# A macaron block (RWKV feed-forward, decayed linear attention, feed-forward): x of the second group loaded second in the queue, and the engines' steps reordered

## What was changed

SyncE's list of loads takes x of the second group (`load_x(1)`, 256 KB) directly behind the first half of x of the first group, ahead of the weights `fk` and `fr` of 256 KB each. The lists of steps of TensorE, ScalarE, VectorE and GpSimd are written anew; some steps change their engine (`square:0a` goes from ScalarE to VectorE, `w_low:k` from VectorE to GpSimd, `w_low:v` stays on GpSimd but later). Every step still computes the same. Of the moves by SyncE, `k_move:1` goes ahead of `y_move:0`.

```diff
--- before.py
+++ after.py
@@ -30,56 +30,57 @@
 
 
 PE_ORDER = """
-warm:12 turn:0 warm:8 ffn_k:0a ffn_k:0b turn:1 ffn_r:0 ffn_v:0a ffn_v:0b turn:2 ffn_k:1 ffn_r:1 ffn_v:1 b_turn:0
-turn:3 q:0 k:0 q:1 v:0 ffn_k:2 k:1 v:1 g:0 g:1 ffn_r:2 ffn_v:2 scores:0 ffn_k:3 ffn_r:3 q:2 k:2 g:2 scores:1 numer:0
-state:0 ffn_v:3 k:3 q:3 v:2 g:3 v:3 scores:2 numer:1 state:1 q:4 v:4 k:4 scores:3 numer:2 state:2 k:5 project:0 q:5
-project:1 numer:3 state:3 scores:4 q:6 g:4 k:6 q:7 v:5 project:2 k:7 numer:4 scores:5 state:4 turn:4 project:3 g:5
-g:6 numer:5 scores:6 state:5 v:6 g:7 turn:5 numer:6 scores:7 state:6 v:7 project:4 ffn_k:4 y_turn:6 project:5 numer:7
-project:6 y_turn:7 ffn_r:4 turn:6 project:7 ffn_k:5 ffn_v:4 ffn_r:5 turn:7 ffn_k:6 ffn_v:5 ffn_r:6 ffn_k:7a ffn_k:7b
-ffn_v:6 ffn_r:7 ffn_v:7a ffn_v:7b
+warm:12 turn:0 warm:8 ffn_k:0a ffn_k:0b turn:1 ffn_v:0a ffn_r:0 ffn_k:1 ffn_v:0b turn:2 ffn_r:1 ffn_v:1 b_turn:0
+turn:3 q:0 k:0 g:0 g:1 q:1 k:1 ffn_k:2 ffn_r:2 v:0 scores:0 k:2 q:2 v:1 k:3 ffn_k:3 ffn_v:2 g:2 q:3 numer:0 state:0
+scores:1 ffn_r:3 v:2 v:3 scores:2 numer:1 state:1 ffn_v:3 k:4 v:4 k:5 q:4 scores:3 numer:2 state:2 g:3 v:5 q:5 g:4
+project:0 numer:3 state:3 scores:4 k:6 q:6 project:1 project:2 scores:5 numer:4 state:4 k:7 q:7 project:3 g:5 v:6
+scores:6 numer:5 turn:4 g:6 v:7 g:7 turn:5 state:5 scores:7 numer:6 state:6 project:4 project:5 ffn_k:4 y_turn:6
+numer:7 ffn_r:4 y_turn:7 project:6 turn:6 project:7 ffn_k:5 ffn_v:4 ffn_k:6 turn:7 ffn_r:5 ffn_r:6 ffn_v:5 ffn_k:7a
+ffn_k:7b ffn_v:6 ffn_r:7 ffn_v:7a ffn_v:7b
 """
 ACT_ORDER = """
-decays:0 rests:0 prev_k:0 w_high:fk w_high:fr turned:0 prev_r:0 relu:0a w_high:fv relu:0b mix_r_high:0 square:0a
-turned:1 prev_k:1 ffn_gate:0 prev_r:1 w_high:k w_high:q turned:2 mix_r_high:1 prev_k:2 relu:1 prev_r:2 square:1
-norm:3 ffn_gate:1 w_high:v x_high:0 turned:3 prev_r:3 prev_k:3 q_neg:0 mix_k_high:2 mix_r_high:2 q_exp:0 k_neg:0
-k_exp:0 q_neg:1 q_exp:1 values:0 w_high:g mix_k_high:3 relu:2 k_neg:1 k_exp:1 w_high:o square_high:2 mix_r_high:3
-values:1 b_norm:1 ffn_gate:2 gates:0 gates:1 relu:3 x_high:1 square:3 ffn_gate:3 q_neg:2 q_exp:2 square_high:3
-k_neg:2 gates:2 k_exp:2 b_norm:2 k_neg:3 q_neg:3 k_exp:3 q_exp:3 values:2 b_norm:3 gates:3 x_high:2 values:3 q_neg:4
-y_high:0 values:4 k_neg:4 q_exp:4 k_exp:4 k_neg:5 k_exp:5 y_high:1 q_neg:5 q_exp:5 x_high:3 q_neg:6 q_exp:6 gates:4
-k_neg:6 k_exp:6 y_high:2 values:5 q_neg:7 q_exp:7 k_neg:7 k_exp:7 norm:4 y_high:3 turned:4 prev_r:4 prev_k:4 gates:5
-mix_r_high:4 norm:5 mix_k_high:4 y_high:4 gates:6 values:6 turned:5 prev_k:5 gates:7 prev_r:5 mix_k_high:5 values:7
-y_high:5 y_high:6 relu:4 square:4 mix_r_high:5 norm:6 y_high:7a y_high:7b square_high:4 turned:6 ffn_gate:4 prev_k:6
-prev_r:6 relu:5 mix_k_high:6 square:5 square_high:5 mix_r_high:6 ffn_gate:5 turned:7 prev_k:7 relu:6 prev_r:7
-mix_k_high:7a mix_k_high:7b square:6 square_high:6 ffn_gate:6 mix_r_high:7a relu:7a relu:7b mix_r_high:7b square:7b
-square_high:7a square_high:7b ffn_gate:7
+rests:0 prev_k:0 decays:0 turned:0 prev_r:0 w_high:fr relu:0a relu:0b turned:1 mix_r_high:0 prev_k:1 prev_r:1
+w_high:q ffn_gate:0 mix_r_high:1 w_high:fk relu:1 w_high:v turned:2 prev_k:2 ffn_gate:1 prev_r:2 w_high:k norm:3
+x_high:0 w_high:g turned:3 prev_k:3 prev_r:3 mix_k_high:2 q_neg:0 k_neg:0 q_exp:0 gates:0 k_exp:0 mix_r_high:2
+b_norm:1 q_neg:1 gates:1 q_exp:1 k_neg:1 k_exp:1 relu:2 w_high:o x_high:1 square:2 mix_k_high:3 values:0 ffn_gate:2
+w_high:fv k_neg:2 k_exp:2 q_neg:2 mix_r_high:3 q_exp:2 square_high:2 values:1 k_neg:3 k_exp:3 gates:2 relu:3 q_neg:3
+q_exp:3 square_high:3 b_norm:2 values:2 values:3 ffn_gate:3 x_high:2 k_neg:4 values:4 k_exp:4 k_neg:5 q_neg:4
+y_high:0 k_exp:5 q_exp:4 gates:3 q_neg:5 y_high:1 values:5 q_exp:5 x_high:3 gates:4 y_high:2 k_neg:6 k_exp:6 q_neg:6
+q_exp:6 y_high:3 k_neg:7 k_exp:7 q_neg:7 q_exp:7 norm:4 gates:5 values:6 turned:4 prev_k:4 prev_r:4 gates:6 norm:5
+mix_k_high:4 y_high:4 turned:5 values:7 prev_k:5 gates:7 prev_r:5 y_high:5 mix_k_high:5 mix_r_high:4 relu:4
+mix_r_high:5 square:4 square_high:4 y_high:6 y_high:7a ffn_gate:4 y_high:7b turned:6 prev_k:6 prev_r:6 mix_k_high:6
+relu:5 square:5 mix_r_high:6 square_high:5 turned:7 relu:6 prev_k:7 prev_r:7 mix_k_high:7a mix_k_high:7b
+square_high:6 ffn_gate:5 ffn_gate:6 mix_r_high:7a relu:7a mix_r_high:7b square_high:7a relu:7b square:7b
+square_high:7b ffn_gate:7
 """
 DVE_ORDER = """
-stats:0a stats:0b moments:0 norm:0a gammas:0 norm:0b mask:0 mix_k:0a mix_k:0b stats:1 moments:1 mix_r:0a mix_r:0b
-norm:1 square:0b stats:2 moments:2 mix_k:1 norm:2 mix_r:1 ffn_out:0a ffn_out:0b stats:3 b_stats:0a moments:3
-mix_r_low:1 b_stats:0b mix_k:2 b_moments:0 mix_r:2 b_norm:0 w_low:k w_low:q first_low:0 ffn_out:1 mix_k:3 mix_r:3
-b_stats:1 q_phi:0 mix_k_low:2 k_phi:0 w_low:fv mix_r_low:2 b_moments:1 q_phi:1 w_low:g k_flip:0 square:2 k_phi:1
-mix_r_low:3 b_flip:1 k_flip:1 w_low:o mask:1 ffn_out:2 powers:0 x_low:1 k_decay:0 masked:0 q_phi:2 q_decay:0
-residual:2 b_stats:2 k_phi:2 s_add:0 b_moments:2 outputs:0 ffn_out:3 b_flip:2 b_stats:3 y_flip:0 b_moments:3 k_phi:3
-masked:1 q_phi:3 k_flip:2 k_flip:3 b_flip:3 q_decay:2 masked:2 outputs:1 gated:0 s_add:1 y_flip:1 q_decay:3 q_phi:4
-y_low:0 s_add:2 k_phi:4 gated:1 outputs:2 masked:3 b_residual:0 k_flip:4 q_phi:5 k_phi:5 b_residual:1 x_low:3
-y_flip:2 stats:4 k_flip:5 s_add:3 outputs:3 q_decay:5 masked:4 q_phi:6 gated:2 moments:4 y_flip:3 k_phi:6 q_decay:6
-b_residual:2 q_phi:7 k_flip:6 gated:3 outputs:4 y_flip:4 k_phi:7 s_add:4 k_flip:7 b_residual:3 masked:5 stats:5
-moments:5 mix_k:4 mix_r:4 gated:4 s_add:5 masked:6 outputs:5 y_flip:5 outputs:6 masked:7 mix_k:5 mix_r:5 s_add:6
-gated:5 gated:6 b_residual:4 b_residual:5 stats:6 moments:6 outputs:7 b_residual:6 gated:7a gated:7b stats:7a
-square_low:4 y_low:7b b_residual:7 stats:7b mix_k:6 moments:7 mix_r:6 norm:7a norm:7b mix_k_low:6 square_low:5
-ffn_out:4 mix_k:7a mix_r_low:6 mix_k:7b mix_r:7a mix_r:7b mix_k_low:7b ffn_out:5 square_low:6 square:7a residual:5
-mix_r_low:7b ffn_out:6 square_low:7b residual:6 ffn_out:7a ffn_out:7b residual:7b
+stats:0a stats:0b moments:0 norm:0a norm:0b stats:1 mix_k:0a mix_k:0b moments:1 norm:1 mix_r:0a mix_r:0b square:0a
+square:0b stats:2 moments:2 mix_k:1 mix_r:1 norm:2 w_low:q ffn_out:0a stats:3 ffn_out:0b residual:0a moments:3
+b_stats:0a square:1 b_stats:0b b_moments:0 mix_k:2 b_norm:0 mix_r:2 ffn_out:1 first_low:0 w_low:g mix_k:3 mix_r:3
+b_stats:1 b_moments:1 q_phi:0 k_phi:0 gammas:0 b_flip:1 k_flip:0 q_phi:1 mask:0 k_phi:1 k_flip:1 x_low:1 powers:0
+w_low:o mix_k_low:3 k_phi:2 mask:1 w_low:fv q_phi:2 k_decay:0 square_low:2 k_phi:3 ffn_out:2 masked:0 b_stats:2
+b_moments:2 square:3 k_flip:2 q_phi:3 q_decay:0 s_add:0 outputs:0 b_flip:2 masked:1 k_decay:1 k_flip:3 square_low:3
+q_decay:3 y_flip:0 outputs:1 s_add:1 x_low:2 masked:2 ffn_out:3 y_flip:1 b_stats:3 gated:0 k_decay:2 b_moments:3
+k_phi:4 b_norm:3 b_flip:3 k_phi:5 outputs:2 q_phi:4 gated:1 s_add:2 k_flip:4 masked:3 y_flip:2 k_flip:5 b_residual:0
+q_phi:5 s_add:3 outputs:3 y_low:1 gated:2 y_flip:3 y_low:2 masked:4 k_decay:4 q_phi:6 q_decay:5 b_residual:1 k_phi:6
+b_residual:2 stats:4 k_flip:6 gated:3 s_add:4 k_decay:5 masked:5 moments:4 k_phi:7 outputs:4 y_flip:4 b_residual:3
+q_phi:7 stats:5 k_flip:7 moments:5 q_decay:7 outputs:5 gated:4 y_flip:5 mix_k:4 mix_r:4 masked:6 mix_k_low:4 s_add:5
+y_low:4 k_decay:6 mix_k:5 gated:5 mix_r:5 outputs:6 b_residual:4 s_add:6 masked:7 b_residual:5 stats:6 moments:6
+gated:6 outputs:7 gated:7a norm:6 gated:7b b_residual:6 stats:7a b_residual:7 mix_k:6 stats:7b moments:7 mix_r:6
+mix_k_low:6 norm:7a norm:7b ffn_out:4 mix_r_low:6 square:6 mix_k:7a mix_k:7b mix_r:7a mix_r:7b mix_k_low:7a
+mix_k_low:7b ffn_out:5 square_low:6 square:7a mix_r_low:7b square_low:7a residual:5 square_low:7b ffn_out:6
+residual:6 ffn_out:7a ffn_out:7b residual:7b
 """
 POOL_ORDER = """
-rstd:0 w_low:fr rstd:1 mix_r_low:0 rstd:2 residual:0a residual:0b rstd:3 b_rstd:0 w_low:v residual:1 w_low:fk
-mix_k_low:3 b_rstd:1 square_low:2 square_low:3 q_decay:1 b_rstd:2 residual:3 b_rstd:3 k_decay:1 x_low:2 s_decay:1
-k_decay:2 s_decay:2 q_decay:4 s_decay:3 k_decay:3 y_low:1 y_low:2 rstd:4 s_decay:4 k_decay:4 y_low:3 k_decay:5
-q_decay:7 rstd:5 s_decay:5 y_low:4 k_decay:6 mix_k_low:4 s_decay:6 mix_r_low:4 y_low:5 mix_k_low:5 y_low:6 rstd:6
-mix_r_low:5 y_low:7a rstd:7 residual:4 mix_k_low:7a mix_r_low:7a square_low:7a residual:7a
+rstd:0 rstd:1 w_low:fr mix_r_low:0 rstd:2 mix_r_low:1 residual:0b rstd:3 b_rstd:0 w_low:k residual:1 w_low:fk
+mix_k_low:2 b_rstd:1 w_low:v mix_r_low:2 residual:2 mix_r_low:3 b_rstd:2 q_decay:1 s_decay:1 q_decay:2 residual:3
+b_rstd:3 k_decay:3 y_low:0 s_decay:2 x_low:3 s_decay:3 q_decay:4 s_decay:4 y_low:3 q_decay:6 rstd:4 s_decay:5 rstd:5
+y_low:5 s_decay:6 mix_k_low:5 mix_r_low:4 rstd:6 y_low:6 y_low:7a y_low:7b mix_r_low:5 square_low:4 rstd:7 residual:4
+square_low:5 mix_r_low:7a residual:7a
 """
 
 SP_ORDER = """
```

(4 more changed lines are left out.)

## What the kernel has to compute

```python
def ffn(x):                                  # x: layer-normed
    xr = mu_r * x + (1 - mu_r) * x_prev      # x_prev: shifted by one token
    xk = mu_k * x + (1 - mu_k) * x_prev
    return sigmoid(xr @ W_r.T) * (square(relu(xk @ W_k.T)) @ W_v.T)

def attn(x):                                 # x: layer-normed
    q, k, v = phi(x @ W_Q.T), phi(x @ W_K.T), x @ W_V.T        # phi = elu + 1
    S_t = g * S_(t-1) + outer(k_t, v_t); z_t = g * z_(t-1) + k_t    # g = sigmoid(decay_log), per head
    out = (S_t . q_t) / (z_t . q_t + 1e-6)
    return (out * sigmoid(x @ W_g.T + b_g)) @ W_O.T

x = x + 0.5 * ffn(layernorm(x))
x = x + attn(layernorm(x))
x = x + 0.5 * ffn(layernorm(x))
```

## The kernel as it stood

| | before |
|---|---|
| median time of 3 runs | 144.3 us (144.2 to 144.31) |
| time of the profiled execution | 144.42 us |
| its span on the slowest core | 142.6 us (cores 141.8 to 142.6) |
| TensorE busy (matmul) | 133.3 us, 93% of the span |
| VectorE, ScalarE, GpSimd busy | 115.5, 92.0, 65.0 us |
| granted TensorE clock, mean of each core | 0.995 to 1.0 |
| DMA | 10.24 MB, mean 72 GB/s |
| chain that ended last | PE 33%, DVE 23%, ACT 13%, issue 13%, DMA 6% |

### Profiler output for the unedited kernel

One profiled execution on the slowest core, in us unless ns is written; L12 is line 12 of the kernel. 1 busy time (PEld: TensorE's weight loads), 2 busy tenths in 40 slices (PEclk: granted clock), 3 DMA queues, 4 the chain that ended last, 5 costly groups with the idle time before them and its releaser, 6 DMA issues.

```text
span 142.6 us, 4106 instructions; the slowest of 8 cores (141.8 to 142.6 us)
## 1 busy us (share of the span) xinstructions
PE 133.3 (93%) x1508; PEld 124.2 (87%) x1508; DVE 115.5 (81%) x249; ACT 92.0 (65%) x183; POOL 65.0 (46%) x97
## 2 busy tenths in 40 slices
PE   7895788999999999999999999999999999999990
PEld 7785676999999999899999899999888989999980
DVE  0778899799796996999589999799686858687882
ACT  3198999999855726744445057666667436989940
POOL 4145374936600365662553004854686089223431
PEclk9999999999999999999999999999999999999998
DMA  3999800000026000344240037205403100000223
GB/s 114 240 294 333 273 2 5 2 0 0 5 64 156 0 5 2 90 94 117 59 92 5 1 77 161 62 5 120 105 0 60 23 0 5 0 0 5 75 95 126
DMA packets 10676, 10.24 MB, mean 72 GB/s; under 512 B 1312, under 2 KB 9248, under 8 KB 10656
## 3 DMA queue, kind: packets, MB, share of 16 engines
q1 hardware_dynamic: 10368, 9.84, 26.2%
q10 hardware_dynamic: 288, 0.14, 0.3%
HBM read 4.47 MB, written 1.05 MB: 39 GB/s over the span
## 4 chain that ended last, share of the span: by engine, by line
PE 33%; DVE 23%; ACT 13%; issue 13%; DMA 6%; SPq 5%; POOL 3%; POOLq 1%; DVEq 0%; ACTq 0%
PE ring L950 23%; DVE at L857 4%; PE ps_qk L1081 2%; DMA yt<-raw_ 2%; PE ring L986 2%; DMA X<-x 2%; DVE bn L738 2%; SPq L362 2%; DMA kt<-raw_ 2%; DVE y L890 2%; DVE yg L917 2%; SPq L373 2%; PE ps_num L1110 2%; DVE qd L442 1%; PE ring L1027 1%
## 5 line engine op out<-in xcount | busy, mean ns | idle before, releaser
L450 POOL TENSOR_TENSOR yl<-yg,yh 128x512 fp32r<-128x512 f32 (+1 forms) x7 | 8.5, 1208 | 22.1 <-ACT yh L679 11.9
L645 ACT ACTIVATE ex_q<-ring 128x512 f32<-128x512 f32 x8 | 4.8, 596 | 10.4 <-PE ring L950 10.4
L738 DVE BATCH_NORM_STATS2 bn<-X 128x6 f32<-128x256 f32 x24 | 9.0, 415 | 2.6 <-DMA X<-x 2.5
L489 POOL TENSOR_TENSOR rs<-ve,m_half 128x2 f32<-128x2 f32 x12 | 8.7, 721 | 3.9 <-DVE ve L748 3.1
L857 DVE TENSOR_TENSOR at<-ps_qk,dmask 128x512 f32<-128x512 f32 x16 | 10.2, 681 | 0.0
L428 POOL TENSOR_TENSOR X<-X,fout 128x256 f32<-128x256 f32 (+1 forms) x6 | 6.1, 1009 | 7.2 <-DVE fout L804 4.2
L1081 PE MATMUL ps_qk<-phi_q,phi_k 64*128 64x128 f32 x128 | 9.3, 285 | 0.0
L1110 PE MATMUL ps_num<-vv,at 128*64 128x65 f32 x256 | 9.2, 224 | 0.0
L785 DVE SCALAR_TENSOR_TENSOR mix_k<-ring,small_sb,mix_k 128x256 f32<-128x256 f32 x16 | 7.0, 474 | 2.5 <-issue 2.4
L846 DVE STREAM_TRANSPOSE raw_<-phi_k 128x512 f32<-128x512 f32 x8 | 8.8, 1117 | 0.0
L1081 PEld LDWEIGHTS ps_qk<-phi_q,phi_k 64*128 64x128 f32 x128 | 7.8, 187 | 1.0 <-DVE phi_q L832 0.4
(11 more groups left out here) (151 smaller groups left out, 440.6 us busy)
## 6 DMA issues: line engine op xcount, KB each, us to landing
kt<-raw_ SPq DMA_DIRECT2D x16, 128.0 KB, 2.6
yt<-raw_ SPq DMA_DIRECT2D x24, 64.0 KB, 2.1
out<-X SPq DMA_DIRECT2D x8, 128.0 KB, 2.2
X<-x SPq DMA_DIRECT2D x3, 256.0 KB, 6.4
xn_f<-xn_f SPq DMA_DIRECT2D x12, 64.0 KB, 2.1
phi_k<-w_k SPq DMA_DIRECT2D x1, 512.0 KB, 8.6
phi_q<-w_q SPq DMA_DIRECT2D x1, 512.0 KB, 9.4
qd<-w_v SPq DMA_DIRECT2D x1, 512.0 KB, 10.2
```

Source lines behind the costliest of these rows:

```text
L450: eng.tensor_tensor(in_blocks(yl[c % 2], half), yg[:, :, cols_of(half)].rearrange("p n (d t) -> p n d t", t=ROWS), in_blocks(yh[c % 2], ha ...
L489: pool.tensor_tensor(rs[:, at_, :], ve[:, at_, :], m_half[:, :], ALU.pow).then_inc(s_rstd[key], 1)
L645: act.activation(ex[m][:, :, :], tile(m, i)[:, :].rearrange("p (d t) -> p d t", d=2), ACT.Relu, scale=-1.0).then_inc(s_neg[m], 1)
L738: last = dve.bn_stats(bn[:, at_, z, :], X[:, Z * g + z, :])
```

## Timing with the edit

Slower: a run takes 1.7% more time than it did.

The changed kernel took 146.71 us (146.41 to 147.07) against 144.3 us: ratio 1.017, 95% interval 1.0139 to 1.0201. It is slower by 2.4 us.

What follows compares the result with a forecast made beforehand. The prediction took TensorE to bound the kernel from the attention projections on, with gains possible only before 24.87 us. Its sum was 144.3 - 0.5 (head) + 0.1 (dense stretch) = 143.9 us, between 142.5 and 145.3.

Steps and rivals of the forecast that it cites:

- the chain that releases the first q product: Before the attention: output, residual, LayerNorm and transpose of group 0 release the first q product at 24.4 us, not 24.87.
- The gain at the head: Before 24.87 us, where TensorE waits: transpose of group 1 about 1.2 us sooner, first q product 0.5 us sooner.
- The early load: In the head: x of group 1 comes one or two transfers sooner, 0.84 us each, helping its transpose start sooner.
- The weights of the feed-forward's k: In the head: they land 0.84 us later, but the first feed-forward k product waits for the mix, not for them.
- The rival that it named: Group 0's residual chain slips another 1.5 us, or early gate projections and numerator order stall TensorE: about 145.3 us; slower 0.32.
- The dense stretch: From the attention projections on, where TensorE is always busy: nothing to gain there, and the new order may lose 0.1 us.

## Review

### Why the prediction was wrong

It forecast 143.9 us, a small gain; the kernel took 146.71 us, outside the range of 142.5 to 145.3 us and on the other side.

**The main cause.** The change moves one step, the subtraction that makes the low part of k's weights (128x1024 elements, 2.34 us), from VectorE behind the attention's LayerNorm to GpSimd beside it. On GpSimd it started 0.31 us behind the first of VectorE's two normalisations and held up the second, which took 2.56 us in place of about 0.5. TensorE had no other work and stood idle for 2.90 us, and in that gap, or up to 1.5 us behind it, its granted clock fell from 2.4 to 1.2 GHz on seven of the eight cores of the profiled execution. With that subtraction made to start behind the normalisation, and nothing else altered, the kernel took 144.36 us (1.0009 of the kernel before, 0.9988 to 1.003): the whole loss was gone. With that one step moved in the kernel before, the time rose by 3.6%, to about 149.6 us; there GpSimd had two such subtractions in a row and held up both normalisations.

The step that failed is the time of the chain that releases the first q product. The prediction made the output, residual, LayerNorm and transpose of group 0 that chain and put its end at 24.4 us. Its sum has no term for the subtraction that now ran on GpSimd at the same time as that LayerNorm, and none for any step that changes its engine. The runs showed 26.42 us on the mean core, as the two normalisations took 2.90 us in place of 0.89.

- **The gain at the head: right.** The prediction put the transpose of group 1 some 1.2 us sooner; it came 1.22 us sooner on the profiled cores, 1.68 on the mean core. It put the first q product at 24.4 us in place of 24.87. Without the collision the product started at 24.29 us on the mean core (25.17 before); with it, at 26.42. So the collision is worth 26.42 - 24.29 = 2.13 us at that point, against a gain of 0.88.
- **The early load: no gain by itself.** The prediction gave part of the gain to the earlier x. With the load alone moved in the kernel before, the first q product started at 25.14 us against 25.17 on the mean core, and the two times, 144.31 and 144.85 us, show no gain against 144.34. The weights of the feed-forward's k were to land later without anything waiting for them, and that held: in the changed kernel no row shows TensorE or ScalarE waiting for them. With the load alone moved, ScalarE waited 0.65 us for the weights of r on one core.
- **The rival that it named: the right chain, another mechanism.** That the chain "slips by another 1.5 us behind the reordered VectorE and ScalarE steps" was to give 145.3 us. The chain slipped by 2.13 us, not because another step stood in front of it in its engine's list, but because two engines got into each other's way.
- **The clock: left out.** From the first q product to the end the mean core lost 118.08 - 117.16 = 0.92 us. On the one core whose clock did not fall that stretch was 117.25 us; in a run where 12 unused matmuls filled the gap and kept the clock up, five cores took 117.19 us. So the idle gap of 2.90 us went with about 1 us more behind it. This is read from cores compared; the time of that run, 147.89 us, does not show it, as on three cores a move of y landed late.
- **The dense stretch: mis-sized.** It was to lose 0.1 us. Without the collision the mean core took 117.68 us from the first q product on, 0.52 us more than before, and the slowest waited 1.4 us for x of group 1 to come through the moves between partitions. That is why the head's 0.88 us did not show in the time: the slowest core sets it. So even without the collision the forecast gain was not there.

### What to carry to other kernels

When a step moves between VectorE and GpSimd, draw up what the other of the two does at that moment, not only what stands in front of it on its own engine. Here a GpSimd subtraction of 2.34 us that started just ahead of an SBUF-to-SBUF operation of 0.5 us on VectorE cost that operation 2.05 us; started behind it, it cost VectorE nothing. Little decides it: on one core of the run with 12 unused matmuls, where the subtraction started 0.75 us behind the first normalisation, and not 0.3, the two normalisations took 0.85 us and not 2.90. Where TensorE's only work hangs on that short operation, the gap can cost more than itself, since the clock came back late on seven of eight cores. A busy share near 1 hides this (14.93 of 15.13 us); the granted clock of the stretch shows it (0.79).

### What the runs showed of the hardware

In these kernels VectorE and GpSimd instructions held each other up until the other's end, and the one that started first went through. The held normalisation ended 0.25 us behind the GpSimd instruction (24.93 against 24.68 us), and where GpSimd had two in a row, 2.37 and 2.39 us, the two normalisations took 2,504 and 2,544 ns. The Trainium skill says so in "SBUF — State Buffer", section "Who interferes with whom": the two engines share a pair of ports, held for a whole instruction; VectorE needs it in a 2-port mode, which `tensor_scalar` can enter, or, against a GpSimd instruction that reads SBUF, when it has two inputs in SBUF; and "Issue order, not op shape, decides who blocks." These traces agree, in both directions. In the changed kernel a GpSimd subtraction (1.28 us) starts 0.19 us ahead of VectorE's `wl_g`, which takes 2.17 us:

```profile
27.58 1.28 POOL L389 TENSOR_TENSOR wl_fk<-raw_,wh_fk 128x512 fp32r<-128x512 f32 x1
...
27.77 2.17 DVE L389 TENSOR_TENSOR wl_g<-gate,wh_g 128x1024 fp32r<-128x1024 f32 x1 [0.25 <-ACT wh_g L526]
```

In the kernel where the subtraction for k waits for the normalisation, `wl_g` starts 0.08 us ahead of a GpSimd addition, takes 1.23 us, and it is the addition (1.28 us in the changed kernel) that takes 2.30 us:

```profile
25.32 1.23 DVE L391 TENSOR_TENSOR wl_g<-gate,wh_g 128x1024 fp32r<-128x1024 f32 x1 [0.26 <-ACT wh_g L528]
25.40 2.30 POOL L431 TENSOR_TENSOR X<-X,fout 128x512 f32<-128x512 f32 x1
```

Two rows mark the limits. GpSimd's subtraction for k in the changed kernel started 0.20 us before the first normalisation ended (22.03 us and 508 ns) and still took 2.34 us, no more than the 2.38 us of the kernel where it starts later; so no hold shows over the last part of a VectorE instruction. And not every pair collides: VectorE's `fout`, with one of its two inputs in PSUM, took 0.68 us beside that subtraction (at 23.54 us, in the kernel where it starts later) and 0.67 us with GpSimd idle (at 25.54 us, in the changed kernel).

The clock was not expected either: after 2.90 us without matmuls it stood at 0.50, and on the slowest core it came back only in the window from 31 to 32 us, after about six microseconds of nearly full work; on the other six it was back by 30.2 us. The same gap on core 7 left it at 1.00; what sets the two apart, these traces do not show.
